# Mixture-of-experts stage of a decoder layer: four row buffers with the gates in the rows, and the rest of W2 on TensorE and ScalarE

### What is the reference?

```python
xt = x.reshape(-1, H)                       # 4096 tokens, H = 256
gout = xt @ Wg.T
topv, topi = jax.lax.top_k(gout, K)         # K = 2 of E = 8
w = jax.nn.softmax(topv, axis=-1)
...
g = jnp.einsum('th,efh->etf', xt, W1) + b1[:, None, :]     # F = 512
v = jnp.einsum('th,efh->etf', xt, W2) + b2[:, None, :]
h = jax.nn.silu(g) * v
eo = jnp.einsum('etf,ehf->eth', h, W3) + b3[:, None, :]
out = jnp.einsum('eth,te->th', eo, comb)    # comb: the two gates of each token
...
x = _layernorm(x + out)
```

### What does the change do?

There are four buffers of gathered rows in place of two (`ROWBUFS`). The rows in DRAM are two floats longer and hold the token's two gates, so one gather brings both, and VectorE picks the gate of the right choice with one small instruction per tile (`pick_gate`). The DMA of gates and its list of indices are gone. The rest of W2 is no longer a subtraction on GpSimd: TensorE multiplies W2 by the identity and the rounded part by the negative identity into the same bank, and ScalarE copies the bank. The hardware loops over tiles of TensorE, ScalarE and VectorE are written out.

```diff
-    x2_d = nc.dram_tensor("x2_rows", (TOK, DIM), F32, kind="Internal").ap()
+    x2_d = nc.dram_tensor("x2_rows", (TOK, DIM + TOPK), F32, kind="Internal").ap()
...
-        xg = view(1, 2, DIM)
+        xg = view(1, ROWBUFS, DIM + TOPK)
...
-            sp.dma_start(gate_d.rearrange("(p c) o -> p (c o)", p=P), gates[:, :, :].rearrange("p j t -> p (j t)")).then_inc(s_gate, 16)
+            sp.dma_start(x2_d[:, DIM:DIM + TOPK].rearrange("(t p) j -> p t j", p=P), gates[:, :, :]).then_inc(s_gate, 16)
...
+            def w2_rest(e):
+                pe.wait_ge(r_w2h, e + 1)
+                for n in range(2):
+                    half = 2 * e + n
+                    part = slice(half * FF, (half + 1) * FF)
+                    if half >= 3:
+                        pe.wait_ge(r_w2l, half - 2)
+                    bank = PS[:, REST_BANKS[half % 3], :]
+                    mm(bank, ident, w2_raw[:, part], start=True, stop=False)
+                    mm(bank, neg_ident[:, :], w2H[:, part], start=False, stop=True).then_inc(p_w2, 1)
...
             for _, job, k in epilogue().table:
+                if (job, k) == ("x2T", 0):
...
+                    w2_rest(0)
+                    w2_rest(1)
                 product(epilogue(), job, k)
...
             mm(PS[:, 1, 0:ROWTILES * NE], ones_b[:, :], both_b, start=True, stop=True).then_inc(r_pre, 1)
+
+            for e in range(2, 6):
+                w2_rest(e)
...
                 last.then_inc(r_list, 1)
+            for e in range(6, NE):
+                w2_rest(e)
...
             def tokensT(s, nth, h):
-                pe.wait_ge(m_in[h], at(nth, 32, 32))
+                pe.wait_ge(m_in[s % ROWBUFS], 16 * (s // ROWBUFS + 1))
...
+            def rest_w2(e):
+                for half in (2 * e, 2 * e + 1):
+                    act.wait_ge(p_w2, half + 1)
+                    A(w2L[:, half * FF:(half + 1) * FF], PS[:, REST_BANKS[half % 3], :], ACT.Copy).then_inc(r_w2l, 1)
...
-            done(V.tensor_scalar(lane_g, entry_i, 254, 5, ALU.bitwise_and, ALU.logical_shift_left))
-            done(V.tensor_scalar(part_i, entry_i, 1, 5, ALU.bitwise_and, ALU.logical_shift_left))
-            done(V.tensor_tensor(lane_g, lane_g, part_i, ALU.bitwise_or))
-            done(V.tensor_scalar(part_i, entry_i, 8, None, ALU.logical_shift_right))
-            done(V.tensor_tensor(gate_l[:, :].bitcast(I32), lane_g, part_i, ALU.bitwise_or))
...
+            def pick_gate(s, nth, h):
+                ve.wait_ge(m_in[s % ROWBUFS], 16 * (s // ROWBUFS + 1))
+                V.tensor_tensor_reduce(choice_sum[:, :], xg[:, s % ROWBUFS, DIM:DIM + TOPK], choice_hot[:, s, :], 1.0, 0.0,
+                                       ALU.mult, ALU.add, slot_gate[:, s:s + 1]).then_inc(m_pick, 1)
...
-                G.tensor_tensor(w2L[:, part], w2_raw[:, part], w2H[:, part].bitcast(F32), ALU.subtract).then_inc(r_w2l, 1)
...
             def gather(s, nth, h):
-                G.indirect_dma_start(out=xg[:, h, :], out_offset=None, in_=x2_d,
-                                     in_offset=bass.IndirectOffsetOnAxis(ap=gather_l[:, s:s + 1], axis=0)).then_inc(m_in[h], 16)
-                G.indirect_dma_start(out=slot_gate[:, s:s + 1], out_offset=None, in_=gate_d,
-                                     in_offset=bass.IndirectOffsetOnAxis(ap=gate_l[:, s:s + 1], axis=0)).then_inc(m_in[h], 16)
+                G.indirect_dma_start(out=xg[:, s % ROWBUFS, :], out_offset=None, in_=x2_d,
+                                     in_offset=bass.IndirectOffsetOnAxis(ap=gather_l[:, s:s + 1], axis=0)).then_inc(m_in[s % ROWBUFS], 16)
...
-            gather(*tile(0, 0))
-            gather(*tile(0, 1))
-            transposed(*tile(0, 0))
-            gather(*tile(0, 2))
+            for n in range(ROWBUFS):
+                gather(*tile(0, n))
+            row_buffer_free(*tile(0, 0))
+            gather(*tile(0, ROWBUFS))
             for n in range(1, MOE_TILES):
-                transposed(*tile(0, n))
-                gather(*tile(0, n + 2))
+                if n + ROWBUFS < MOE_TILES:
+                    row_buffer_free(*tile(0, n))
+                    gather(*tile(0, n + ROWBUFS))
                 scatter(*tile(0, n - 1))
```

More of the change, by code:

```diff
@@ L51 @@
 STORES = 4
+ROWBUFS = 4
 LOOK = 6
@@ L161 @@
 PRODUCT_BANKS = (7, 3)
+REST_BANKS = (4, 5, 6)
 def bank_of(number):
@@ L175, in decoder_kernel @@
                    WgT, W1T, b1, W2T, b2, W3T, b3, consts, out):
-    x2_d = nc.dram_tensor("x2_rows", (TOK, DIM), F32, kind="Internal").ap()
+    x2_d = nc.dram_tensor("x2_rows", (TOK, DIM + TOPK), F32, kind="Internal").ap()
     sum_d = nc.dram_tensor("sum_rows", (TOK + P, DIM), F32, kind="Internal").ap()
-    gate_d = nc.dram_tensor("gate_rows", (P * TOPK * ROWTILES, 1), F32, kind="Internal").ap()
     with ExitStack() as ctx:
@@ L195, in decoder_kernel @@
         logits = sb("logits", [P, ROWTILES, NE])
-        gates = sb("gates", [P, TOPK, ROWTILES])
+        gates = sb("gates", [P, ROWTILES, TOPK])
         w1H, w2H = (sb(name, [P, NE * DC * FF], F32R) for name in ("w1H", "w2H"))
@@ L204, in decoder_kernel @@
         hT = sb("hT", [P, FF])
-        ARENA = 32 * 1024 + 512
+        ARENA = 32 * 1024 + 520
         with nc.sbuf_tensor("arena", [P, ARENA], F32) as arena:
@@ L288, in decoder_kernel @@
         gather_l = sb("gather_l", [P, LIST_COLS], U32)
-        scatter_l, gate_l = sb("scatter_l", [P, LIST_COLS], U32), sb("gate_l", [P, LIST_COLS], U32)
+        scatter_l = sb("scatter_l", [P, LIST_COLS], U32)
+        choice_hot, choice_sum = sb("choice_hot", [P, LIST_COLS, TOPK]), sb("choice_sum", [P, TOPK])
+        neg_ident = sb("neg_ident", [P, P], F32R)
         slot_gate = sb("slot_gate", [P, LIST_COLS])
-        code_i, entry_i, part_i, lane_g = (view(1, LIST_COLS, dt=I32) for _ in range(4))
+        code_i, entry_i, part_i = (view(1, LIST_COLS, dt=I32) for _ in range(3))
         gap, gate_a, gate_b = (view(1, ROWTILES) for _ in range(3))
         used[1] = mark
-        xg = view(1, 2, DIM)
+        xg = view(1, ROWBUFS, DIM + TOPK)
         b1_t, b2_t = view(1, 2, FF), view(1, 2, FF)
@@ L307, in decoder_kernel @@
         s_b = [sem(f"tile_bias_in{h}") for h in range(2)]
+        s_negI = sem("neg_ident")
         s_wOH, s_wOL = sem("wO_rounded"), sem("wO_rest")
@@ L327, in decoder_kernel @@
         s_sum, s_gate = sem("sum_rows_set"), sem("gates_out")
-        m_in, m_out = [sem(f"tokens_in{h}") for h in range(2)], [sem(f"rows_out{h}") for h in range(2)]
+        m_in, m_out = [sem(f"tokens_in{h}") for h in range(ROWBUFS)], [sem(f"rows_out{h}") for h in range(2)]
         c_in, s_out = [sem(f"mix_in{h}") for h in range(DEPTH)], [sem(f"out_stored{h}") for h in range(STORES)]
         m_xt, m_xs, m_g, m_v, m_ht, m_o = sem("xgT_mm"), sem("xgT_sb"), sem("g_mm"), sem("v_mm"), sem("hT_mm"), sem("o_mm")
+        m_pick = sem("slot_gate_picked")
+        p_w2 = sem("w2_rest_mm")
         m_xh, m_gb, m_vb, m_si_, m_h, m_hs, m_yo = sem("xgT_rounded"), sem("g_bias"), sem("v_bias"), sem("silu"), sem("h_sb"), sem("hT_sb"), sem("yo_sb")
@@ L397, in store_x2 @@
                 sp.wait_ge(d_x2, at(i, TT, TT))
-                sp.dma_start(x2_d[ds(i * SEQ, SEQ), :].rearrange("(a p) d -> p a d", p=P), x1_s).then_inc(s_x2out, 16)
+                sp.dma_start(x2_d[ds(i * SEQ, SEQ), 0:DIM].rearrange("(a p) d -> p a d", p=P), x1_s).then_inc(s_x2out, 16)
                 sp.dma_start(sum_d[ds(i * SEQ, SEQ), :].rearrange("(a p) d -> p a d", p=P), x1_s).then_inc(s_x2out, 16)
@@ L670, in _ @@
             run(last_round())
+            def w2_rest(e):
[8 more added lines that the diff above has]
+                    mm(bank, neg_ident[:, :], w2H[:, part], start=False, stop=True).then_inc(p_w2, 1)
             weighted(epilogue(), -1)
             for _, job, k in epilogue().table:
+                if (job, k) == ("x2T", 0):
+                    pe.wait_ge(s_negI, 1)
+                    pe.wait_ge(d_z, at(NB, PAIRS, 0))
+                    w2_rest(0)
+                    w2_rest(1)
                 product(epilogue(), job, k)
@@ L687, in _ @@
                 last.then_inc(r_list, 1)
+            for e in range(6, NE):
+                w2_rest(e)
             def expert_of(s):
-                return pe.value_load(expert[0:1, ds(s, 1)], min_val=0, max_val=NE - 1)
+                return pe.value_load(expert[0:1, s:s + 1], min_val=0, max_val=NE - 1)
             def tokensT(s, nth, h):
-                pe.wait_ge(m_in[h], at(nth, 32, 32))
+                pe.wait_ge(m_in[s % ROWBUFS], 16 * (s // ROWBUFS + 1))
                 for k in range(DC):
-                    last = nc.tensor.transpose(PS[:, 0, k * P:(k + 1) * P], xg[:, h, k * P:(k + 1) * P], ident)
+                    last = nc.tensor.transpose(PS[:, 0, k * P:(k + 1) * P], xg[:, s % ROWBUFS, k * P:(k + 1) * P], ident)
                 last.then_inc(m_xt, 1)
@@ L731, in _ @@
             pe.wait_ge(r_w1l, NE)
-            pe.wait_ge(r_w2l, NE)
+            pe.wait_ge(r_w2l, 2 * NE)
```

(97 more changed lines are left out.)

### What does the profiler show before the change?

The page is one execution under the profiler, slowest core; times in us unless marked ns, Lnnn a source line. Parts: engine busy times, 40 slices in busy tenths (PEclk is TensorE's granted clock), DMA queues, the critical chain, the costliest instruction groups (busy, mean ns, idle before and its releaser), DMA issues.

```text
span 1633.4 us, 28060 instructions
## 1 busy us (share of the span) xinstructions
PE 1316.3 (81%) x8084; PEld 950.8 (58%) x8161; DVE 1017.7 (62%) x3124; ACT 703.3 (43%) x1851; POOL 709.4 (43%) x941
## 2 busy tenths in 40 slices
PE   4599998998998998999989883277887778778880
PEld 2365665765765765756656553166666666666660
DVE  5677677687677677686776758833444343434436
ACT  1266566566576566566665663121121211122110
POOL 1135335245254254253353434445455544455454
PEclk9599999999999999999999996588899998999895
DMA  4300010010010000000000044145444554465446
GB/s 151 84 1 14 27 40 22 7 40 27 6 35 27 27 14 27 27 14 27 27 14 1 27 166 153 50 114 106 94 112 105 114 104 102 105 114 108 102 90 210
DMA packets 78384, 107.53 MB, mean 66 GB/s; under 512 B 11296, under 2 KB 47648, under 8 KB 78144
## 3 DMA queue, kind: packets, MB, share of 16 engines
q1 hardware_dynamic: 62208, 87.25, 18.9%
q0 software_dynamic: 16064, 18.93, 7.0%
HBM read 84.09 MB, written 22.05 MB: 65 GB/s over the span
## 4 chain that ended last, share of the span: by engine, by line
PE 49%; DVE 17%; DMA 13%; issue 8%; ACT 7%; POOL 6%; SPq 0%; DVEq 0%; POOLq 0%; ACTq 0%
DMA slot_gate<-gate_rows,gate_l 11%; PE PS L635 9%; PE PS L619 6%; PE PS L546 5%; PE PS L725 5%; PE PS L703 5%; PE PS L609 5%; ACT arena L794 4%; POOL sum_rows L1435 3%; DVE arena L1010 3%; PE PS L481 3%; PE PS L536 2%; POOL arena L1426 2%; ACT w2H L770 2%; PE PS L507 2%
## 5 line engine op out<-in xcount | busy, mean ns | idle before, releaser
L1386 POOL TENSOR_SCALAR arena<-arena 128x512 f32<-128x512 f32 (+3 forms) x512 | 276.9, 546 | 415.4 <-DVE arena L1015 412.0
L794 ACT ACTIVATE arena<-arena 128x512 f32<-128x512 f32 (+3 forms) x512 | 285.4, 558 | 157.9 <-DVE arena L1010 153.3
L1010 DVE CUSTOM_DVE_ANT_0 arena<-PS,cst 128x512 f32<-128x512 f32 (+3 forms) x512 | 243.5, 476 | 10.3 <-PE PS L609 10.2
L619 PE MATMUL PS<-cst,arena 128*128 128x128 f32 x1280 | 224.8, 289 | 18.7 <-ACT arena L813 10.0
L1435 POOL DMA_INDIRECT sum_rows<-arena,scatter_l x71 | 114.7, 1616 | 220.6 <-DVE arena L1282 204.6
L619 PEld LDWEIGHTS PS<-cst,arena 128*128 128x128 f32 x1280 | 142.1, 143 | 101.0 <-issue 47.0
L609 PE MATMUL PS<-w2H 64*128 64x512 f32 (+3 forms) x1536 | 190.4, 353 | 12.5 <-DVE arena L1010 12.1
L891 ACT ACTIVATE hT<-PS 128x512 f32<-128x512 f32 x71 | 42.5, 598 | 317.0 <-PE PS L717 317.0
L635 PE MATMUL PS<-arena 128*64 128x512 f32 (+3 forms) x1024 | 156.1, 446 | 8.9 <-DVE w2H L925 8.2
L609 PEld LDWEIGHTS PS<-w2H 64*128 64x128 f32 x1536 | 116.2, 188 | 77.5 <-DVE arena L1010 49.1
L813 ACT ACTIVATE arena<-PS 128x512 f32<-128x512 f32 (+3 forms) x256 | 110.2, 431 | 113.1 <-PE PS L619 113.1
(11 more groups left out here) (166 smaller groups left out, 2374.2 us busy)
## 6 DMA issues: line engine op xcount, KB each, us to landing
arena<-in_b SPq DMA_DIRECT2D x142, 256.0 KB, 4.3
arena<-in_xT SPq DMA_DIRECT2D x8, 512.0 KB, 3.9
arena<-in_cT SPq DMA_DIRECT2D x8, 512.0 KB, 5.4
arena<-in_x SPq DMA_DIRECT2D x8, 512.0 KB, 4.1
x_rows<-arena SPq DMA_DIRECT2D x8, 512.0 KB, 3.0
sum_rows<-arena SPq DMA_DIRECT2D x8, 512.0 KB, 4.0
arena<-in_W1T SPq DMA_DIRECT2D x1, 4096.0 KB, 24.0
arena<-in_W3T SPq DMA_DIRECT2D x1, 4096.0 KB, 15.8
```

The source lines that it names most:

```text
L619: last = nc.tensor.transpose(PS[:, 4 + e, j * P:(j + 1) * P], prob[:, u % BUFS, j * P:(j + 1) * P], ident)
L794: A(prob[:, b, 0:n], prob[:, b, 0:n], ACT.Exp, bias=smin[:, b:b + 1], scale=-1.0, accum_out=ssum[:, b:b + 1]).then_inc(a_e, 1)
L1010: V.tensor_tensor_reduce(prob[:, b, 0:n], PS[:, score_bank(r, u), 0:n], cst[:, C_MASK + SEQ - n:C_MASK + SEQ], 1.0, 3.0 * FAR, ALU.add, AL ...
L1386: G.tensor_scalar(prob[:, b, 0:n], prob[:, b, 0:n], sinv[:, b:b + 1], 1.0, ALU.mult, ALU.mult).then_inc(g_n, 1)
```

### How long did it take before?

| what | value |
|---|---|
| time, median of 3 runs | 1656.68 us (1632.26 to 1666.87) |
| profiled execution, its time | 1635.16 us |
| profiled execution, its span | 1633.4 us |
| TensorE, busy share of the span | 81% |
| VectorE, ScalarE, GpSimd, busy share | 62%, 43%, 43% |
| expert stage, 1101.4 to 1553.5 us: TensorE busy, granted clock | 360.71 us of 452.10 us, 0.91 |
| landing of the gate DMA in the chain that ended last | 11% of the span |
| W2 rest on GpSimd, 978.2 to 1014.2 us | 8 instructions, median 2.394 us |

### What was predicted before the run?

The prediction took TensorE to set the expert stage's pace once the wait went; from 1656.68 us, about 130 us off the stage and 5 us for the W2 rest, tables and gate store made about 1522 us, range 1488 to 1570.

### What happened to the run time?

Change in run time: -10.4%.

The changed kernel takes 1474.19 us (median of 4 runs, 1472.03 to 1476.06), the kernel before 1658.05 us (median of 4, 1632.26 to 1666.87). The ratio is 0.8964, with a 95% interval of 0.8848 to 0.908. The kernel before scatters by some per cent from execution to execution, and the ratio is taken from its less disturbed ones.

What follows compares the result with a forecast made beforehand.

Steps and rivals of the forecast that it cites:

- which wait: Expert stage: TensorE waits 91.4 us for gathered tokens, 1.50 us a tile, all put down to the gate DMA.
- what sets the pace then: Expert stage without the wait: TensorE sets the pace, 5.91 us a tile, or near 5.44 us if its clock rises.
- the order on GpSimd: Expert stage: with two buffers a gather stands behind an earlier tile's scatter, so every second tile meets a late gather.
- the time that the gains were taken from: Whole kernel: the forecast gains were subtracted from 1656.68 us.
- I take about 130: Expert stage, 71 tiles: about 130 us gained, chosen between 106 and 140 us.
- the wait alone: Expert stage: if only TensorE's wait goes, a tile takes 5.91 us and 106 us are gained.
- with the clock: Expert stage: if the granted clock of 0.91 rises too, tiles approach 5.44 us and 140 us are gained.
- 5 us in sum: W2 rest off GpSimd and less table work, against added TensorE and ScalarE work and a slower gate store: 5 us gained.
- slower gate store: Gate store in 8-byte pieces: claimed slower, counted within the net gain of 5 us, no size of its own.
- The rival: Expert stage: serial scatters reach 7.4 us a tile, nothing gained, near 1650 us; chance of ending within 2% was 0.05.

### Why was the prediction wrong, and where it was right?

**The main cause of the gain.** In the kernel before, TensorE stood idle because the transposes of a tile waited for its rows and its gates on one semaphore, and the gate DMA, issued after the row gather, landed last. With that wait alone moved to VectorE, and two buffers, the gate DMA and the loops left as they were, the kernel took 1509.37 us, a ratio to the kernel before of 0.9204 with an interval of 0.9107 to 0.9302; the full change has 0.8964. In the expert stage TensorE's idle time was 103.3 us before, 100.3 us of it this wait, and 2.9 us after the full change; without the wait its granted clock was 1.00 instead of 0.91, which took another 42.7 us off its busy time.

**Right: which wait, and what sets the pace then.** The forecast said that TensorE waits for tokens, that the wait is put down to the gate DMA, and that TensorE would then set the pace, at near 5.44 us a tile if its clock rose. The tile takes 5.31 us, and TensorE is busy for 368.51 of 371.40 us.

**Only half right: why the data came late.** The forecast said "The reason is the order on GpSimd: with two buffers the gather for tile n+2 stands behind the scatter of an earlier tile". That order stands as before in the kernel with two buffers and gates in the rows, which took 1482.23 us, 8 us more than with four. Four buffers with the gate DMA kept took 1492.51 us, so gathering further ahead ends the wait too. Either remedy ends the wait almost alone (134.5 and 142.5 us in the stage), so neither alone can be called the one that did it, and their gains don't add up (143.1 us together). Behind the order on GpSimd, TensorE has 7.13 us of other work from the end of one W3 product to the transposes that need the new rows; the rows alone took 7.98 us from there in a late case, rows and gates 11.2 us in the kernel before. The order is nearly harmless until the gate DMA adds 3.2 us.

**The terms that were mis-sized.** The forecast was 1522 us and the time 1474.19 us, 48 us less and below the range of 1488 to 1570 us. The step that failed is the sum: its largest slip is the time that the gains were taken from, 21.5 us, then come the gain of the stage, 13 us too low, and the routing stage and the end, 12 us too low together; the last 1 us is rounding and the distance of the profiled run from the median.
- "I take about 130" for the expert stage, from a span of 106 (the wait alone) to 140 (with the clock): it was 143.1 us, 100.4 us of idle time and 42.7 us of busy time. The clock came back whole, from 0.91 to 1.00, so the upper end was the right one, and even it was 3 us low. This is 13 us of the miss.
- "5 us in sum" for the W2 rest, the tables and the slower gate store: the first scatter came 14.5 us earlier. With the W2 rest put back on GpSimd it came at 1077.1 us instead of 1065.0 us, so some 12 us of it is that move alone. The forecast counted which engine gets the work, and not that GpSimd's subtractions held up VectorE, on the path that ends in the row lists: the same eight instructions took 13.80 us beside them and 2.69 us without. This is 9.5 us of the miss; the shorter end adds 2.5 us. The gate store was slower, as forecast (12.9 us to its landing instead of 4.5 us), but it landed at 1028.0 us, 18.9 us before the first gather, and cost nothing.
- The gains were read from an execution of 1635.16 us and taken off the median of 1656.68 us. The 21.5 us between the two were treated as a part that the change leaves alone, and the change left nothing of them: its profiled run took 1475.09 us, its median is 1474.19 us. The kernel before differs from run to run (1627.59 to 1684.24 us in 22 further runs, while each version without the long wait kept within 7 us), and what the record shows of the difference goes with TensorE's clock, not with the length of the wait: the run of 1627.59 us had a mean granted clock of 0.928, one of 1650.20 us had 0.910, and in the kernel that differs from it only by written-out loops, profiled at 1645.23 us, the stage had the same idle time (104.0 against 103.3 us) and 9.4 us more busy time. With the long wait gone, the clock was 1.00 in the stage. Why it differs between executions with the wait stays open.

**The rival.** Scatters waiting for one another, with a time near 1650 us, did not bind. They land 4.0 us after the start of their issue in the median after the change, less than the 5.31 us of a tile. 8 of 71 scatters waited for the one before, 18.6 us in all, and TensorE's idle time of 2.9 us leaves no room for a cost.

**The written-out loops** give nothing: alone they measure 0.9991, with an interval of 0.9948 to 1.0033.

### What carries over to other kernels?

When the profile names a DMA as the releaser of a wait, ask who needs that data: a small transfer that shares a semaphore with a large one makes its reader wait for both, and moving the wait to the engine that uses the small one recovered most of the gain here (ratio 0.9204 against 0.8964), at no cost in buffers. Before adding up the gains of two remedies, ask whether they cure the same wait. And take a gain read from one profiled execution off that execution's own time.

### What did the runs show of the hardware?

- A gather of 128 single floats (512 bytes) took longer to land, from its own issue, than the 128 KB row gather issued before it: 5.5 against 3.2 us in the median of the run that differs from the kernel before by the wait for the gates, moved to VectorE. In the kernel before, in its expert stage, it was 4.2 us (2.2 to 6.6) against 2.9 us (2.7 to 5.6). Why it does is open. The Trainium skill, page "DMA: Bandwidth & Descriptors", section "Rules for kernel authors", advises to coalesce many small transfers and says that under 64 KB one pays mostly overhead; the trace agrees that joining them pays, since the rows that hold the gates landed in 3.2 us too, without a second transfer.
- A wait in about every second tile cost the clock as well: 0.91 granted over the expert stage with the wait and 1.00 without, 42.7 us of busy time. The Trainium skill, page "TensorE: Matmul & The Clock Gate", section "HAM oscillation — how this bites in real kernels", describes a loop in which every DMA wait sends TensorE back to the lower clock; the trace agrees in part, with W3 products of 418 ns in the mean before and 391 ns after. Not every wait had this effect, and its length alone does not tell: in the kernel before, two transposes took 0.69 us after a wait of 2.82 us, and 0.44 us, the time at the upper level of the clock, after one of 3.09 us:

```profile
1232.11 0.69 PE L696 MATMUL PS<-cst,arena 128*128 128x128 f32 x2 [2.82 <-DMA slot_gate<-gate_rows,gate_l]
...
1247.34 0.44 PE L696 MATMUL PS<-cst,arena 128*128 128x128 f32 x2 [3.09 <-DMA slot_gate<-gate_rows,gate_l]
```

- Subtractions on GpSimd (2.39 us each in the median) slowed VectorE: four one-input instructions on 128x256 took 5.42 us instead of 1.38 us, a cast of 128x64 2.38 us instead of 0.21 us, about the length of one subtraction. Not every instruction was held up: the four that find the eight largest values took 0.37 us in all beside the subtractions, and as long without. The Trainium skill, page "GPSIMD Engine Reference", section "Key points", says that GpSimd shares its SBUF interfaces with VectorE and contends with instructions in a 2-port mode or with two SBUF inputs; the trace agrees that some of VectorE's instructions and GpSimd's contend.
